# An eight-core model block with linear attention, RWKV and FP4 FFNs: first loads split and sorted, two quantiser tables in place of three, new queue orders and PSUM homes

### What does this kernel compute?

```python
# layer 0 attention: 32 heads of width 4, two decays m per head
q, k = rope(x @ Wq.T), rope(x @ Wk.T); v = x @ Wv.T
phi_q, phi_k = elu(q) + 1, elu(k) + 1
beta = clip(sigmoid(x @ Wbeta.T + bbeta), 0.85, 0.9995); mix = softmax(x @ Wmix.T + bmix)
K = K * beta + phi_k                       # a scan over the 256 tokens
S = S * beta + phi_k (outer) v
y = sum_m (phi_q S) / (phi_q K + 1e-6) * mix
z = x + y @ Wout.T + bout                  # then a layer norm
# both FFNs: blocks of 16 along the last axis are rounded to FP4 values and scaled back
scale = maximum(max(abs(xb)) / 6, 1e-12); xn = xb / scale
q = GRID[searchsorted(MID, abs(xn))] * sign(xn) * scale
out = fp4(silu(fp4(x) @ fp4(w_gate).T) * (fp4(x) @ fp4(w_up).T)) @ fp4(w_down).T
# layer 1 attention: RWKV time mixing (k, v, r products, a stable WKV scan over the
# tokens, a gate) and then channel mixing (key, relu squared, value, receptance)
```

### What was edited?

Five things change together. The first loads: of the modulation weights only the 128 KB for shift and scale of the first attention come first, then the 128 KB of the constants with the identity and the centring matrix, then the value, beta and mix weights, the query and key weights, the small vectors, the angles, the second pair's x, the rest of the constants, and the other 640 KB of modulation weights last. A product, a copy and a scale of their own (first_modulation, first_scale) use the first slice. The quantiser no longer writes a third table (minus the top of the block over 6); it multiplies by the scale table and by -1 in one instruction instead. The lists of calls of TensorE, VectorE, ScalarE and GpSimd are in other orders. BANK places the results in other half banks. A few semaphores are joined or renumbered for that.

```diff
-BANK = {"a_b0": (6, 12), "a_b1": (8, 14), "a_den": (8, 4), "a_fk": (12, 10), "a_fq": (14, 4), "a_mix": (10, 8),
...
+BANK = {"a_b0": (4, 10), "a_b1": (6, 4), "a_den": (12, 8), "a_fk": (8, 0), "a_fq": (10, 12), "a_mix": (0, 6),
...
-        xblk = [sb(f"xblk{l}", [P, 4, NT * H // BLK]) for l in range(2)]
-        blk = [sb(f"blk{l}", [P, 4, NT * I_FF // BLK]) for l in range(2)]
+        xblk = [sb(f"xblk{l}", [P, 3, NT * H // BLK]) for l in range(2)]
+        blk = [sb(f"blk{l}", [P, 3, NT * I_FF // BLK]) for l in range(2)]
...
             sp.dma_start(cT[:, :, :], a["cT"]).then_inc(s_cond, 16)
             sp.dma_start(of_pair(xa, 0), x_v[0, :, :, :]).then_inc(s_x[0], 16)
-            sp.dma_start(wmod[:, :, :], a["wmod"].rearrange("l p n -> p l n")).then_inc(s_wmod, 16)
-            sp.dma_start(wqk_raw, a["wqk"]).then_inc(s_wqk, 16)
-            sp.dma_start(const[:, :], a["const"]).then_inc(s_const, 16)
-            sp.dma_start(vec[:, :], a["vec"]).then_inc(s_small, 16)
+            sp.dma_start(wmod[:, 0, 0:2 * H], a["wmod"][0, :, 0:2 * H]).then_inc(s_wmod0, 16)
+            sp.dma_start(const[:, 0:2 * P], a["const"][:, 0:2 * P]).then_inc(s_ident, 16)
             sp.dma_start(wvT, a["wv"]).then_inc(s_wv, 16)
             sp.dma_start(wbmT, a["wbm"]).then_inc(s_wv, 16)
+            sp.dma_start(wqk_raw, a["wqk"]).then_inc(s_wqk, 16)
+            sp.dma_start(vec[:, :], a["vec"]).then_inc(s_small, 16)
             by_angle = a["bbeta"].rearrange("(h u f) m -> f h u m", u=2, f=2)
             for f in range(2):
                 sp.dma_start(bbeta[f * 64:(f + 1) * 64, :], by_angle[f, :, :, :]).then_inc(s_small, 16)
             sp.dma_start(bmix[:, 0:2], a["bmix"]).then_inc(s_small, 16)
             sp.dma_start(bout[:, :], a["bout"].rearrange("o h -> h o")).then_inc(s_small, 16)
+            angles_at = CONST_AT["angles"][0]
+            sp.dma_start(const[:, angles_at:], a["const"][:, angles_at:]).then_inc(s_turn, 16)
             sp.dma_start(of_pair(xa, 1), x_v[1, :, :, :]).then_inc(s_x[1], 16)
+            sp.dma_start(const[:, 2 * P:angles_at], a["const"][:, 2 * P:angles_at]).then_inc(s_const, 16)
+            sp.dma_start(wmod[:, 0, 2 * H:6 * H], a["wmod"][0, :, 2 * H:6 * H]).then_inc(s_wmod, 16)
+            sp.dma_start(wmod[:, 1, :], a["wmod"][1, :, :]).then_inc(s_wmod, 16)
             sp.wait_ge(s_zero, 1)
...
             power_a0(0)
-            mixed_weights(0)
-            mixed_weights(1)
             power_a0(1)
             power_z0(0)
             power_z0(1)
+            mixed_weights(0)
             power_f0(0)
-            power_f0(1)
+            mixed_weights(1)
             mixed_weights(2)
             mixed_weights(3)
+            power_f0(1)
             power_z0(2)
             power_z0(3)
...
+            def first_modulation():
+                act.wait_ge(s_mod_mm, 1)
+                s.activation(mod_cols[:, 0, SA:CA + 1, :].rearrange("p k b -> p (k b)"), half("mod_a", 0)[:, 0:2 * NB], ACT.Copy).then_inc(s_mod, 1)
+
+
             def modulations(l):
-                act.wait_ge(s_mod_mm, l + 1)
-                s.activation(mod_cols[:, l, :, :].rearrange("p k b -> p (k b)"), half("mod", l)[:, 0:6 * NB], ACT.Copy).then_inc(s_mod, 1)
+                act.wait_ge(s_mod_mm, l + 2)
+                k0 = (GA, SA)[l]
+                s.activation(mod_cols[:, l, k0:, :].rearrange("p k b -> p (k b)"), half("mod", l)[:, k0 * NB:6 * NB], ACT.Copy).then_inc(s_mod, 1)
 
 
             def decay():
...
             table(EXP)
             condition()
-            modulations(0)
+            first_modulation()
             a1n(0)
             a1(0, 0)
-            modulations(1)
             a1(0, 1)
             a1b(0)
             a3(0, 0)
+            a3s(0, 0)
             a3(0, 1)
-            a3m(0)
-            a3s(0, 0)
             a3s(0, 1)
-            decay()
             a2(0, 0)
             a2(0, 1)
-            weight_magnitudes(0, 0)
+            a3m(0)
+            modulations(0)
+            a3t(0)
             a1n(1)
-            a3t(0)
             a1(1, 0)
             a1(1, 1)
+            a3(1, 0)
+            modulations(1)
             a2(1, 0)
-            a3(1, 0)
+            a2(1, 1)
+            a3s(1, 0)
             a3(1, 1)
+            a3s(1, 1)
+            a5y(0)
             a3m(1)
-            a3s(1, 0)
-            a3s(1, 1)
+            a6s(0)
+            a6s(1)
             a3t(1)
-            a2(1, 1)
-            a5y(0)
-            a6s(0)
             a6n(0)
+            weight_magnitudes(0, 0)
+            a6n(1)
             a7(0)
-            a6s(1)
+            a7(1)
             a8(0)
-            a6n(1)
-            a7(1)
-            a1b(1)
             b1v(0, 0)
             a8(1)
             b1n(0, 0)
...
+            def first_modulation():
+                pe.wait_ge(s_scales, 2)
+                pe.wait_ge(s_wmod0, 16)
+                for k in (SA, CA):
+                    last = t_.matmul(half("mod_a", 0)[:, k * NB:(k + 1) * NB], wmod[:, 0, k * H:(k + 1) * H], cT[:, 0, :], start=True, stop=True)
+                last.then_inc(s_mod_mm, 1)
+
+
             def modulations(l):
-                pe.wait_ge(s_scales, 2)
-                pe.wait_ge(s_wmod, 16)
-                for k in range(6):
+                pe.wait_ge(s_wmod, 32)
+                for k in range((GA, SA)[l], 6):
                     last = t_.matmul(half("mod", l)[:, k * NB:(k + 1) * NB], wmod[:, l, k * H:(k + 1) * H], cT[:, l, :], start=True, stop=True)
                 last.then_inc(s_mod_mm, 1)
 
...
             def a1(i):
-                pe.wait_ge(s_const, 16)
+                pe.wait_ge(s_ident, 16)
                 for t in range(NT):
...
-            modulations(0)
-            modulations(1)
+            first_modulation()
             a1(0)
             a3b(0, 0)
             a3b(0, 1)
-            a3m(0)
             a2(0, 0)
             a2(0, 1)
+            modulations(0)
+            modulations(1)
+            a3m(0)
+            pe.wait_ge(s_bm_th, 2)
             a3(0, 0)
-            pe.wait_ge(s_bm_th, 1)
+            pe.wait_ge(s_bm_th, 3)
             a3(0, 1)
             a4d(0)
             a1(1)
-            a3(1, 0)
             a3b(1, 0)
             a3b(1, 1)
...
-            def scale_blocks(part, src, dst, scales, at, nb, put_back, floor):
-
-                top, scale, inv, back = (scales[:, k, at:at + nb] for k in range(4))
+            def scale_blocks(part, src, dst, scales, at, nb, floor):
+
+                top, scale, inv = (scales[:, k, at:at + nb] for k in range(3))
                 if part == 0:
                     return v.tensor_reduce(top, src, AX.X, ALU.max, apply_absolute_value=True)
                 if part == 1:
-                    v.tensor_scalar(back, top, -put_back, -SCALE_MIN, ALU.mult, ALU.min)
                     return v.tensor_scalar(scale, top, 1 / 6.0, floor, ALU.mult, ALU.max)
                 if part == 2:
                     return v.reciprocal(inv, scale)
...
                 low = MAGIC_LOW * MAGIC
                 if part < 2:
                     return v.scalar_tensor_tensor(dst, mag, low, dst, ALU.max, (ALU.add, ALU.subtract)[part])
-                return v.tensor_tensor(dst, dst, spread(scales[:, 3, at:at + nb], nb), ALU.mult)
+                return v.scalar_tensor_tensor(dst, dst, -1.0, spread(scales[:, 1, at:at + nb], nb), ALU.mult, ALU.mult)
 
 
...
+            def first_scale():
+                dve.wait_ge(s_mod, 2)
+                v.tensor_scalar(mod_cols[:, 0, CA, :], mod_cols[:, 0, CA, :], 1.0, None, ALU.add).then_inc(s_scales, 1)
+
+
             def scales(l):
-                dve.wait_ge(s_mod, l + 2)
+                dve.wait_ge(s_mod, l + 3)
                 sqrt_h = H ** 0.5
-                v.tensor_scalar(mod_cols[:, l, CA, :], mod_cols[:, l, CA, :], 1.0, (1.0, sqrt_h)[l], ALU.add, ALU.mult).then_inc(s_scales, 1)
+                if l == 1:
+                    v.tensor_scalar(mod_cols[:, l, CA, :], mod_cols[:, l, CA, :], 1.0, sqrt_h, ALU.add, ALU.mult).then_inc(s_scales, 1)
                 v.tensor_scalar(mod_cols[:, l, CB, :], mod_cols[:, l, CB, :], 1.0, sqrt_h, ALU.add, ALU.mult).then_inc(s_scales, 1)
 
...
             condition()
             a1s(0, 0)
             a1s(0, 1)
+            first_scale()
             a1s(0, 2)
-            scales(0)
+            repeat_value()
+            repeat_beta_mix()
+            biases()
             query_key_by_angle()
-            biases()
-            repeat_beta_mix()
-            repeat_value()
-            weight_scales(0, 0, 0)
             a2x(0, 0)
             a2x(0, 1)
-            weight_scales(0, 0, 1)
             a1s(1, 0)
-            gates()
-            weight_scales(0, 0, 2)
-            a1s(1, 1)
             a3b(0, 0)
             a3b(0, 1)
-            weight_scales(0, 0, 3)
-            weight_scales(0, 1, 0)
+            a1s(1, 1)
+            a1s(1, 2)
             a2p(0, 0)
-            a1s(1, 2)
```

(277 more changed lines are left out.)

435 lines of the change are left out of this document (182 added, 253 removed), and 12 rows, old and new, of the table BANK.

### What does the profiler show before the change?

One profiled execution on the slowest core, in us unless ns is written; L12 is line 12 of the kernel. 1 busy time (PEld: TensorE's weight loads), 2 busy tenths in 40 slices (PEclk: granted clock), 3 DMA queues, 4 the chain that ended last, 5 costly groups with the idle time before them and its releaser, 6 DMA issues. The chain is left out here.

```text
span 226.7 us, 2857 instructions; the slowest of 8 cores (221.3 to 226.7 us)
## 1 busy us (share of the span) xinstructions
PE 170.7 (75%) x802; PEld 115.0 (51%) x802; DVE 169.0 (75%) x361; ACT 141.3 (62%) x409; POOL 52.1 (23%) x87
## 2 busy tenths in 40 slices
PE   0289927987485688787896579988778999777675
PEld 0273303421353436455554458877456788545554
DVE  0259899999999996889889897015767677888720
ACT  2044831053446416988789989999899877646422
POOL 3200800000244947150331120311630202120000
PEclk9999985799966558999999999999997999999967
DMA  5997000000000000000000000000000000000001
GB/s 93 274 242 203 0 0 0 0 3 1 0 0 0 1 3 0 0 1 1 0 3 0 0 0 1 4 0 0 0 0 0 4 0 3 0 0 23 25 0 46
DMA packets 6655, 5.28 MB, mean 23 GB/s; under 512 B 1136, under 2 KB 5872, under 8 KB 6640
## 3 DMA queue, kind: packets, MB, share of 16 engines
q1 hardware_dynamic: 6640, 5.11, 8.6%
HBM read 4.58 MB, written 0.52 MB: 23 GB/s over the span
## 5 line engine op out<-in xcount | busy, mean ns | idle before, releaser
L1254 PE MATMUL ps<-wguT,hqcol 128*128 128x352 f32 x64 | 20.9, 465 | 3.3 <-ACT hqcol L686 3.3
L1600 DVE SCALAR_TENSOR_TENSOR hid<-hidcol,hid 128x704 f32<-128x704 f32 (+2 forms) x20 | 17.1, 861 | 4.0 <-ACT hidcol L699 3.8
L1784 DVE TENSOR_TENSOR_SCAN state<-beta,outer 128x512 f32<-128x512 f32 x16 | 18.3, 1203 | 0.0
L1254 PEld LDWEIGHTS ps<-wguT,hqcol 128*128 128x128 f32 x64 | 11.4, 190 | 9.0 <-issue 4.3
L1271 PE MATMUL ps<-hidcol,wdT 128*128 128x256 f32 (+1 forms) x48 | 13.4, 420 | 3.2 <-ACT hidcol L708 3.2
L1107 PE MATMUL ps<-cT,state 128*128 128x4 f32 x24 | 5.3, 354 | 10.0 <-DMA state<-in_wmod 10.0
L1271 PEld LDWEIGHTS ps<-hidcol,wdT 128*128 128x128 f32 (+1 forms) x48 | 9.4, 207 | 5.9 <-issue 4.8
L1868 DVE TENSOR_TENSOR hid<-th,ps 128x352 f32<-128x352 f32 x16 | 8.1, 510 | 4.6 <-ACT th L693 3.7
L413 POOL TENSOR_TENSOR mean_square_z<-squares_z,eps_tile 128x2 f32<-128x2 f32 x4 | 2.9, 717 | 37.3 <-ACT zn L548 37.3
L403 POOL TENSOR_TENSOR var_of_f<-squares_f,eps_sum 128x2 f32<-128x2 f32 x8 | 3.8, 473 | 30.3 <-ACT hq L533 30.3
L1157 PE MATMUL ps<-hcol,wv_rep 128*128 128x512 f32 x16 | 9.4, 731 | 1.3 <-ACT hcol L567 1.3
(11 more groups left out here) (237 smaller groups left out, 525.4 us busy)
## 6 DMA issues: line engine op xcount, KB each, us to landing
const<-in_const SPq DMA_DIRECT2D x1, 848.0 KB, 10.6
state<-in_wmod SPq DMA_DIRECT2D x1, 768.0 KB, 8.2
xa<-in_x SPq DMA_DIRECT2D x2, 256.0 KB, 5.8
out<-xb SPq DMA_DIRECT2D x4, 128.0 KB, 1.8
outer<-in_wqk SPq DMA_DIRECT2D x1, 256.0 KB, 8.4
ex<-in_w_gate_up SPq DMA_DIRECT2D x2, 128.0 KB, 5.3
hid<-in_w_gate_up SPq DMA_DIRECT2D x2, 128.0 KB, 3.6
fw_key<-in_fw_key SPq DMA_DIRECT2D x1, 256.0 KB, 4.6
```

The source lines that it names most:

```text
L1254: t_.matmul(bank(f"f{l}_{'gu'[g]}{t}", u)[:, 0:I_FF], hqcol[l][:, toks(u)][:, t * P:(t + 1) * P], wguT[:, l, g, :], start=True, stop=True) ...
L1600: return v.scalar_tensor_tensor(dst, mag, low, dst, ALU.max, (ALU.add, ALU.subtract)[part])
L1784: return v.tensor_tensor_scan(state[:, m, c, :], beta[:, m, :], src, 0.0, ALU.mult, ALU.add)
```

### What were the times without the change?

| what | value |
|---|---|
| time, median of 3 runs | 226.87 us (226.28 to 229.12) |
| the profiled execution: its own time | 228.53 us |
| the profiled execution: span of its slowest core, all cores | 226.7 us, 221.3 to 226.7 us |
| busy in the span: TensorE, VectorE, ScalarE, GpSimd | 170.7, 169.0, 141.3, 52.1 us |
| VectorE busy from 6 to 12, 12 to 18, 18 to 24 us | 1.48, 4.29, 4.85 us |
| VectorE busy from 24 to 34, 34 to 60, 60 to 100, 100 to 140 us | 9.93, 26.00, 36.33, 35.77 us |
| VectorE, ScalarE busy from 180 to 227 us | 30.28, 24.69 us |
| granted TensorE clock from 34 to 60, 60 to 100, 100 to 140 us | 0.83, 0.74, 1.00 of full |
| longest wait of TensorE, for the modulation weights | 10.0 us |
| loads, from issue to landing: constants 848 KB, modulation weights 768 KB | 10.6 us, 8.2 us |
| quantiser, 128x704: the multiply L1601 (tensor by tensor), L1593 (scalar, tensor, tensor) | 889 ns, 887 ns |

### What did the forecast say?

Bound by engines in turn: loads to 24 us, VectorE to 140 us, ScalarE to 180 us, then a mixed chain. Terms -5 + 1.5 - 1.5 - 2 = -7 us gave 220 us; predicted 219.5 us, range 213.0 to 226.0.

### What happened to the run time?

The edit cost 2.3% of the run time.

The changed kernel takes 232.95 us (median of 4 runs, 231.74 to 234.36), the kernel before on the same chip 227.97 us (226.28 to 229.12). The ratio is 1.0227, with a 95% interval of 1.0127 to 1.0326. The kernel became slower, by about 5 us. The profiled execution of the changed kernel took 231.74 us. All ratios compare means over runs in which neither die was slowed by a lower clock, so they differ a little from the quotients of the medians given beside them.

A forecast was written before the change was run, and what follows sets the result against it.

The forecast's parts named there:

- Step one, the loads: Kernel start: smaller first loads bring norm, transposes and rope product forward, 5 us off the start of VectorE's gapless stretch.
- 1.5 us given back: Scales of the weights, which filled VectorE's gaps before 24 us, move behind it, a loss of 1.5 us.
- Step two, the quantiser: On VectorE: 20 deleted instructions free 1.8 us, some 1.5 us where VectorE binds; the multiply costs as much as before.
- Step three, the orders: First FFN units before the second pair's end fill ScalarE's half-idle stretch and relieve 140 to 180 us: 2 us gain.
- the strongest way to the other side: New queue waits between second pair's attention and first FFN units lose 7 us and 5 more: 232 us; slower 0.08.
- second mark of that way: From 60 to 100 us the TensorE clock, 0.74 before, falls further; no separate size given.

### Why was the prediction wrong?

Predicted were 219.5 us (213.0 to 226.0) and a gain of 7 us in three terms; measured were 232.95 us, ratio 1.0227 (1.0127 to 1.0326), a loss of 5 us.

**The main cause is the new orders of the engines' lists, with the half banks that go with them.** The kernel before with the new load order and the new quantiser in the old lists takes 227.22 us against 227.33 us, a ratio of 0.998 (0.994 to 1.002). The changed kernel, which differs from that one in orders, half banks and the waits in TensorE's list that go with them, takes 232.67 us on the same chip. So the loads and the quantiser, for which 5 us of gain were forecast (5 less 1.5 given back, and 1.5), brought nothing, and the orders, for which 2 us of gain were forecast, cost about 5.5 us. For the typical core (median of the eight spans) it is 227.9 against 223.2 us, 4.7 us. Where these lie, by starts of the same instruction, median over the cores: 3.1 us have been lost by the first scan of the RWKV part (118.3 against 115.2 us), 1.5 us more from there to the third RWKV product (50.1 against 48.6 us), and about 0.5 us behind it.

**Step one, the loads: 5 us off the start, 1.5 us given back.** Its first half was nearly right: the rope product of VectorE comes at 13.0 us by the median of the cores, in place of 17.6, where 12.5 was forecast. The norm came at 11.1 us, not 9.0: the shift of the norm, from GpSimd, is itself ready only at 11.07 us (10.44 + 0.63) in the changed kernel. The transposes did not stand behind the 848 KB of constants, as the prediction read it: these landed at 13.3 us (issued at 2.69, 10.6 us to landing), and TensorE was at its 24 modulation products from 10.00 us until it took the transposes at 15.11 us. The step that failed is to carry these 5 us on to the end of the kernel: it took VectorE's stretch behind the start for the limit and named nothing else that could end its waits. The gain shrinks to 2.6 us at the first product of value and key (26.5 against 29.1 us) and to 1.3 us at the first product of share and query (46.4 against 47.7 us). With the new loads in the old orders nothing is left even at the first of these (29.4 us). The rows name two reasons. TensorE's list puts the 20 modulation products, whose weights now come last, before the value products (22.12 us, 2.39 us), and the eight value products then take 5.40 us in place of 3.70 on six of the eight cores. On the slowest core the granted clock is 0.76 of full from 24 to 34 us, on that of the kernel before 0.93. And VectorE is left with nothing to fill the wait, as the scales of the weights have moved behind it: on the same cores its busy time from 24 to 34 us falls from 9.93 to 6.42 us (by the median of the eight cores to 7.85), and up to 34 us from 20.89 to 17.75 us. The 1.5 us that the prediction gave for this term was too small. With four scales and the centring moved forward again, VectorE is busy 9.45 us from 24 to 34 us, the first RWKV scan comes at 115.9 in place of 118.3 us, and the typical core takes 224.8 us, 2.0 us over before in place of 4.6. In kernels without the two added table loads the same move gives 2.3 us (225.4 against 227.7 us). So the late scales cost 2.3 to 2.6 us of the typical core. They are the largest single piece of the loss by the orders that a run has shown. The time of the slowest core, which is the time measured, doesn't show this gain: it was 230.75 us against 226.35, ratio 1.0225 (1.013 to 1.0321), since single cores fell behind (below).

**Step two, the quantiser: 1.5 us.** The mechanism held: 20 instructions of 0.18 us are gone (VectorE's busy time falls from 169.0 to 167.3 us), and the multiply by scale and -1 takes 889 ns, as the tensor product did. In time it is worth nothing that can be told: in the old orders loads and quantiser together are 0.998; the quantiser wasn't measured alone. The failing step is to count instructions removed from a nearly full engine as time, where the end is set by chains through several engines.

**Step three, the orders: 2 us of gain, "with much doubt".** Here the sign was wrong. The reason given was that ScalarE would get work in its half-idle stretch from 60 to 100 us and be relieved from 140 to 180 us. It was busy 20.88 us in place of 23.03 in the first, and 38.35 in place of 38.18 us in the second. The term looked at the beginning of the lists alone. Further down, the RWKV part of units 0 and 1 is pulled ahead of the FFN of units 2 and 3. The first RWKV product then comes 10.6 us behind the first scan in place of 13.7, which looks good. But the fourth FFN unit's SiLU comes at 135 us in place of 117 to 119 us. The third RWKV unit takes the third FFN unit's result, and its first steps now stand in the lists of TensorE and ScalarE behind the fourth unit's transposes and copies. On the slowest cores VectorE waits 5.03 us for its key product in place of 3.13, and its RWKV product comes 29.4 us behind the second in place of 24.2. The prediction had named as the strongest way to the other side new waits where the second pair's attention and the first FFN units interleave, with an end at 232 us. The second pair's product of share and query does come 6 us later (80.8 against 74.6 us), but only 3 us of that are left at the first RWKV scan, and part of the loss lies behind it. That the time came out at 232.95, so near to 232, is luck. The second mark of that way didn't come: the granted clock from 60 to 100 us rose, from 0.74 to 0.83, and TensorE had less to do there (24.33 in place of 29.79 us).

**What the two added table loads cost.** The late SiLU lies between exponentials, so ScalarE loads its tables twice more, 1.28 us each, at 133.7 and 138.6 us. In the kernel before, the same two loads cost 2.4 us by the interval's middle (ratio 1.0106, 1.0075 to 1.0136; typical core 2.9 us). In the changed kernel, taking them away gives 0.2 us of the typical core (227.7 against 227.9 us), and the ratios to before, 1.0187 and 1.0201, can't be told apart. ScalarE's busy time from 100 to 140 us falls from 36.60 to 33.77 us. The second RWKV product then comes 19.6 us behind the first scan in place of 21.0, the third 50.5 us behind it in place of 50.4. So the loads are plainly visible and nearly free here, since another chain ends last before the third product; that it is the one through the late FFN units is argued from the lists. The Trainium skill, in "ScalarE: Activation LUTs", section "What ACT_TABLE_LOAD costs", puts a switch at about 1283 ns for the load plus 1380 ns of drain, 2.66 us. The trace agrees on the 1.28 us; a drain it doesn't show, as each of these loads starts 0.02 us behind the activation before it and the next activation 0.01 to 0.02 us behind the load, and two loads placed on ScalarE's path cost 2.4 us, not 5.3. The measurement decides.

**The two halves of the new orders belong together.** With the first half in the old order and the second in the new one the kernel took 237.89 us, 1.0462 (1.0385 to 1.0539), more than with both new. The new second half costs 50.1 to 50.7 us from first RWKV scan to third product, whatever comes before it and with or without the table loads; the old one costs 48.1 and 48.6 us, and 50.3 us with the two table loads added.

**What stays open.** How the 1.5 to 2 us of the second half divide between the late third and fourth unit and the new half banks isn't shown; that the late units cause them is argued from the order of the instructions. Half banks alone weren't tried. Of the 3.1 us up to the first RWKV scan 2.4 us are explained by the late place of the scales, which were moved alone (with the centring of the output weights); the rest isn't assigned.

### What carries over to other kernels?

An earlier start is worth its time only as far as the next instruction that something else ends: follow the gain from milestone to milestone (rope, outer, share, first scan) before it goes into the sum, and look at what sits in each in-order list between a load that was moved back and the next work on the path. Small work that filled a gap is cheap where it was and can cost most of its length where it goes (2.3 to 2.6 us here, for 3.1 us of work that VectorE had done less by 34 us). A new order is judged at the unit that now comes last, not at those that it pulls ahead, and when loads, arithmetic and orders change together, one run with the old orders separates them.

### What did the runs show of the hardware?

The time is set by the slowest of eight cores, and that differs with the kernel. In the kernel before the slowest core lies about 2 us over the typical one, with the scales moved early about 4 us. In the profiled execution of that kernel it is core 4 with 228.6 us at a mean granted clock of 0.907, while core 2, same program, takes 223.0 us at 0.954. From 60 to 80 us the two have 0.59 and 0.74, and core 4's TensorE is busy 11.16 us for 45 products where core 2's is busy 9.22 us for 41. A change that makes the typical core 2.6 us faster was hidden in that. Which feature of the order makes a core fall behind isn't shown.

Eight products of 128x512 took 3.70 us on all eight cores of the kernel before. In the changed kernel they took 5.40 us on six cores and 3.70 us on two, and with the new loads in the old orders 5.22 to 5.40 us on all. The granted clock in these stretches, on the slowest core of the kernel before and then of the changed one:

```profile
25.70:29.50 3.80, 3.78 (x10) 1.44 (x8) 3.73 (x10) 2.69 (x5) 2.75 (x4) 1.00 0.00 0
```

```profile
25.00:30.50 5.50, 5.42 (x10) 2.03 (x8) 2.57 (x4) 2.46 (x7) 0.00 (x0) 0.69 0.00 0
```

3.70 / 5.40 is 0.685, so the clock tells the whole difference: 1.00 is the upper of its two levels (2.4 GHz), 0.69 a mix of both. In the changed kernel the engine had just done 20 products of 4 columns in 2.39 us and 4 more in 0.65 us; before, it came from 16 query and key products without a pause. What came just before doesn't decide it alone: the two cores that took 3.70 us had done the same 24 products in the same times (2.40 and 0.65 us).

A table load lasted 1.28 us, started 0.02 us behind the activation before it, and the next activation started 0.01 to 0.02 us behind it, each of the four times shown.
